# Scatters of routed tokens issued one body later, in slots 1 to 33 in place of 72 to 101

**Trace summary.** The page is one execution under the profiler, slowest core; times in us unless marked ns, Lnnn a source line. Parts: engine busy times, 40 slices in busy tenths (PEclk is TensorE's granted clock), DMA queues, the critical chain, the costliest instruction groups (busy, mean ns, idle before and its releaser), DMA issues.

```text
span 1685.5 us, 33288 instructions
## 1 busy us (share of the span) xinstructions
PE 1500.6 (89%) x10648; PEld 1172.7 (70%) x10648; DVE 1063.0 (63%) x3397; ACT 746.1 (44%) x1560; POOL 833.9 (49%) x928
## 2 busy tenths in 40 slices
PE   6698998898898898887988878899999999999997
PEld 5375575564564654653754436889999999999997
DVE  3466778588478588586686752755555565555553
ACT  1126646455365365364465452433333333333332
POOL 5315435645545555457357342365555545445444
PEclk9679999999799899999999878999999999999999
DMA  3624546636536447455456783455555555564561
GB/s 112 159 50 114 143 110 168 148 103 172 127 106 172 119 124 174 116 153 146 113 143 160 227 233 115 146 177 199 184 203 177 171 204 175 167 207 161 166 207 31
DMA packets 167548, 256.24 MB, mean 152 GB/s; under 512 B 31060, under 2 KB 98574, under 8 KB 167376
## 3 DMA queue, kind: packets, MB, share of 16 engines
q1 hardware_dynamic: 108816, 166.66, 34.3%
q10 hardware_dynamic: 34944, 50.34, 10.3%
q0 software_dynamic: 23616, 37.12, 7.8%
HBM read 173.92 MB, written 75.29 MB: 148 GB/s over the span
## 4 chain that ended last, share of the span: by engine, by line
PE 59%; issue 13%; DVE 10%; POOL 6%; DMA 5%; ACT 4%; SPq 3%; ACTq 0%; DVEq 0%; POOLq 0%
PE yb L1556 14%; PE l1b L1540 14%; PE pab L1376 9%; PE pvb L1488 7%; PE mxb L1444 6%; PE stb L1463 5%; POOL xs L708 3%; DVE unused L1065 3%; DMA qst<-negp 2%; PE pab L1424 2%; DMA spare<-spare 1%; PE rb L1505 1%; ACT hf L974 1%; DVE mxp L1068 1%; ACT parts L941 1%
## 5 line engine op out<-in xcount | busy, mean ns | idle before, releaser
L867 ACT ACTIVATE prob<-stb 124x496 f32<-124x496 f32 (+2 forms) x832 | 398.1, 505 | 380.4 <-PE stb L1463 362.0
L1065 DVE CUSTOM_DVE_ANT_0 unused<-mxb,mask_row 124x372 bf16<-124x372 f32 (+4 forms) x768 | 352.1, 483 | 76.4 <-PE mxb L1444 73.6
L1444 PE MATMUL mxb<-kst,qst 96*124 96x372 bf16 (+4 forms) x1024 | 308.2, 334 | 60.9 <-DVE mxp L1065 36.9
L1556 PE MATMUL yb<-w2p,hp 128*128 x2448 | 334.3, 282 | 12.6 <-DVE yo L1331 12.6
L1540 PE MATMUL l1b<-x2T,w1s 128*128 128x384 f32 x1632 | 338.5, 343 | 1.2 <-DVE x2T L1285 1.2
L1463 PE MATMUL stb<-qst,kst 99*124 99x372 bf16 (+4 forms) x1024 | 306.3, 333 | 36.3 <-DMA qst<-negp 17.9
L1556 PEld LDWEIGHTS yb<-w2p,hp 128*128 128x128 f32 x2448 | 319.7, 189 | 23.2 <-issue 23.1
L974 ACT ACTIVATE hf<-l1b,b1c 128x384 f32<-128x384 f32 x272 | 158.1, 581 | 345.8 <-PE l1b L1540 340.5
L1540 PEld LDWEIGHTS l1b<-x2T,w1s 128*128 128x128 f32 x1632 | 276.4, 190 | 1.6 <-DVE x2T L1285 1.6
L719 POOL TENSOR_SCALAR_AFFINE_SELECT prob<-prob 124x496 f32<-124x496 f32 x192 | 118.3, 624 | 283.1 <-ACT prob L867 282.2
L1317 DVE CAST hp<-hf 128x384 fp32r<-128x384 f32 x272 | 106.4, 391 | 231.6 <-ACT hf L974 226.1
(11 more groups left out here) (182 smaller groups left out, 1553.4 us busy)
## 6 DMA issues: line engine op xcount, KB each, us to landing
w1s<-ws SPq DMA_DIRECT2D x34, 2048.0 KB, 8.9
qk_s<-parts SPq DMA_DIRECT2D x64, 279.0 KB, 4.0
xg<-xs SPq DMA_DIRECT2D x34, 396.0 KB, 8.0
kst<-qk_s SPq DMA_DIRECT2D x32, 279.0 KB, 3.8
qst<-qk_s SPq DMA_DIRECT2D x32, 279.0 KB, 5.3
wraw<-in_w_all ACTq DMA_DIRECT2D x32, 256.0 KB, 3.9
ws<-whi ACTq DMA_DIRECT2D x32, 256.0 KB
ws<-wlo ACTq DMA_DIRECT2D x32, 256.0 KB
```

Source lines behind the costliest of these rows:

```text
L867: act.activation(dst, src, ACT.Exp, scale=DH ** -0.5).then_inc(exp_done, 1)
L1065: done = dve.tensor_tensor_reduce(out=unused[:, n % 2, e * w:(e + 1) * w], in0=src, in1=mask_row[:, T - w:T], scale=1.0, scalar=-3.0e38, o ...
L1444: done = nc.tensor.matmul(out, qst[g % NG][0:ROWS, h + e, TT * i:TT * i + TT], kst[g % NG][0:ROWS, h + e, k0:k0 + w], start=True, stop=True)
L1556: done = nc.tensor.matmul(yb[i][:, 0:D], hp[x][:, n % HPB, 128 * i:128 * i + 128], w2p[w][:, bass.ds(owners[t], 1), m, :], start=(m == 0 a ...
```

**Starting point.**

- median of three runs: 1686.62 us (1682.33 to 1688.77)
- the profiled execution: 1687.18 us, of which 1685.5 us span
- TensorE busy: 1500.6 us, 89%
- VectorE busy: 1063.0 us, 63%
- GpSimd busy: 833.9 us, 49%
- ScalarE busy: 746.1 us, 44%
- mean granted TensorE clock: 0.950

**Computes.**

```
h = concat(x[0:744], x[3:747], x[6:750]) @ W.T + b            # 744 x 256 ("tok")
h = h + attention(layernorm(h))      # 16 heads of 16, causal, softmax
xf = layernorm(h); logits = xf @ wr + br                      # 4 experts
gates, idx = softmax(top2(logits))
y[e] = gelu(xf @ w1[e] + b1[e]) @ w2[e] + b2[e]
out = h + sum over the two chosen e of gate * (y[e] - c[e] + sum(c))   # c[e] = gelu(b1[e]) @ w2[e] + b2[e]
```

**Change tried.** The twelve scatters of a batch leave slots 72 to 101 of the body that routes it. Bodies 2 to 7 issue the scatters of the batch that the body before has routed, as `late_scatter` events in slots 1 to 33. The last body also keeps its own twelve, in slots 72 to 94 as before, and the batch routed in the ending is scattered there as before. The first scatter waits for the row and place counts of the batch that it belongs to. The computation is the same.

```diff
-        for i, s in enumerate((72, 74, 77, 79, 82, 85, 87, 90, 92, 95, 98, 101)):
-            put(72 + 2 * i if last else s, "scatter", i)
+        for i, s in enumerate((1, 3, 6, 9, 13, 15, 18, 21, 24, 27, 30, 33)):
+            put(s, "late_scatter", i)
+            if last:
+                put(72 + 2 * i, "scatter", i)
...
-                    if kind == "scatter":
+                    if kind == "scatter" or kind == "late_scatter" and b >= 2:
+                        routed = b if kind == "scatter" else b - 1
                         if n == 0:
-                            pool.wait_ge(xrow_ready, b * NT)
-                            pool.wait_ge(place_step, b * PLACE_STEPS)
+                            pool.wait_ge(xrow_ready, routed * NT)
+                            pool.wait_ge(place_step, routed * PLACE_STEPS)
                         k, i = divmod(n, NT)
                         pool.indirect_dma_start(
```

**Estimate beforehand.** GpSimd was taken to bound the tails of bodies 1 to 6, masks queuing behind scatters. 52.5 - 20.5 - 1.3 - 0.3 - 0.5 = 29.9 us off 1687.2 gave 1657, range 1640 to 1678.

**Effect.** The edit saved 1.5% of the run time.

The changed kernel takes 1660.3 us (median of four runs, 1656.3 to 1666.8), beside 1684.5 (1682.3 to 1688.8, four runs) before: a ratio of 0.985, with a 95% interval of 0.981 to 0.988. It is 24 us faster. The forecast was 1657, in a range of 1640 to 1678. The profiled execution is the slowest of the four, 1666.8 us, so its stages add up to 20.4 us of gain and not to 24.

The account below looks back on a forecast made before the run.

Parts of the forecast that it names:

- Tails: Bodies 1 to 6, slot 72 to the next body: without scatters each falls to body 0's 25.9 us, gaining 44.3 us.
- rival D: Tails stretched by VectorE's routing steps or the loads, which stay; only the front's charge is left: 1710 us, chance 0.06.
- Openings that suffered from the tail: Slots 0 to 72 of bodies 2 to 6, longer than body 1's after scatters just ahead: 8.2 us gained.
- Stall at slot 11: Bodies 2 to 6: three scatters delay GpSimd's split of x; TensorE idles some 2.5 us before the token matmul, 2.1 net.
- Clock, 2.0 us a body: First 16 slots of bodies 2 to 6: the gap leaves TensorE partly at half speed, costing 2.0 us, bounds nothing and 2.7.
- Rival A: Split of x in time, or (second half) clock stays 1.00 after the gap: 1647 with stall alone, 1635 to 1637; chance 0.16.
- the charge: Stall plus clock loss at the front of bodies 2 to 6: 4.1 us a body, five times, 20.5 us (10.5 to 24).
- The other nine scatters: Late scatters behind the first three of a body fall into GpSimd's idle time, descriptor-space waits included: cost zero.
- rival B: ScalarE waits at slot 39 for scatter landings, 2.2 us in six bodies, 13 in all: 1665 to 1678 us, chance 0.15.
- rival C: Contention: fold and reciprocal's copies out and back each land 4.8 us later; 1680 to 1690 us, no change, chance 0.07.
- Body 7, 2.1 us: Late scatters' cost in body 7: 1.3 us for the reciprocal, 0.3 for the scale, 0.5 for the xrow landing wait.
- the 1.2 us to spare: Slot 39: the last late scatter, issued at slot 33, lands at 253.4 and xrow is written at 254.62, in body 1's times.

Follow-up runs that it names:

- experiment 1: The changed kernel with late scatters at slots 9 to 33, none ahead of GpSimd's split of x (slots 2 to 8): 1651.5 us, ratio 0.980 to the kernel before.
- experiment 6: The changed kernel with two late scatters ahead of the split of x (slots 1, 3, then 9 to 33) in place of three: 1649.8 us, ratio 0.982.
- Experiment 2: The changed kernel, but the batch routed in body 6 is scattered in body 6's own tail, so body 7 has no late scatters: 1662.8 us, ratio 0.987.
- experiment 5: The changed kernel with six scatters of a batch in its own body's slots 74 to 99, six in the next body's slots 10 to 30: 1665.2 us, ratio 0.991.
- Experiment 4: The changed kernel with late scatters behind the split of x (slots 9 to 33), in body 7 earlier at slots 1 to 24: 1646.4 us, ratio 0.977.
- experiment 8: Experiment 4 with body 7's last weight store moved from slot 41 to 46 and its small loads from 50 to 58: 1644.7 us, ratio 0.979.

**Why the prediction was right, and where it was not.**

The balance of bodies 1 to 6 came out as forecast. One term, body 7's, was far too small. That the time lies only 3 us from 1657 is in part luck: the gain by the medians is 24.2 us, not 29.9, and the prediction subtracted from an execution of 1687.2 us, 2.7 above the median of the four. In the profiles the gain is 9.5 us short: 6.1 are body 7's, 4.6 lie in the front, body 0 and the ending, and the tails gave 1.2 more.

- **Tails, 44.3 us.** 45.5 were measured. All six fell to body 0's length; with that rival D (the routing or the loads) is out. The size came from comparing with body 0, so it holds whatever the way. The way that the prediction told, masks behind scatters, is 21.1 us of it; 11.8 are the late copies of the row maxima, and 12.6 the clock, which it counted at the next body's start alone. (The 24.3 us that it reads at a clock of 1.00 is body 1's, at 0.98.)
- **Openings that suffered from the tail, 8.2 us.** They can't be read off alone in the changed kernel, since the new gap lies in the same slots. In experiment 1 the openings without that gap take 20.2 to 21.5 us, against up to 22.7 before, but over slots 0 to 71 its bodies 2 to 6 still lose 5.5 us against body 1, so the 8.2 can't be shown as one sum.
- **Stall at slot 11, 2.5 us, 2.1 of it net.** The five gaps are 2.56, 2.66, 2.65, 2.65 and 2.44 us. In the two bodies whose clock stayed at 1.00 the opening is 2.3 us longer than body 1's. The sum of GpSimd's queue (three times 1.58 us, less 1.25 idle) was right to 0.2 us, and experiments 1 and 6 show that it is the queue: gaps of none, one and two and a half us for none, two and three scatters ahead.
- **Clock, 2.0 us a body.** A mean clock of 0.93, 1.00, 0.87, 0.93 and 1.00 over these openings is 3.4, 0, 6.6, 3.4 and 0 us at half speed (twice the missing share of the stretch). Less the stall, these bodies lost 1.9, 0, 2.9, 1.7 and 0 us to it, a mean of 1.3. It was taken as certain and came in three bodies of five, after gaps of one length. Rival A's second half is what the other two show. Experiment 2 leaves these slots as they are: its gaps of 2.43 to 2.66 us cost clock in two bodies of five. The price had been read from gaps at another place, the body's first score matmul. There clock was lost after each of the three gaps before (2.39 to 2.96 us), and after all five of experiment 5, which are shorter. So the length of a gap alone did not settle it. Together, the charge was 18.0 us in these slots, of 20.5 forecast; experiment 1 got 15.0 back.
- **The other nine scatters, 0.** Bodies 2 to 6 lost 21.2 us in slots 0 to 71 against body 1's 84.0, and 18.0 of it in slots 0 to 15. Of the other 3.2 us, 2.1 are in body 6 alone (mean clock 0.97 in slots 16 to 71); the others lost 0.1 to 0.5. The waits for descriptor space hit no one, as forecast.
- **Late landings (rival B).** In bodies 2 to 6 ScalarE waited less than 0.1 us to write xrow, but by little: it was free 6.4 to 6.6 us after the last scatter's start, and that scatter landed in 5.0 to 6.5. The Trainium skill's fit for one DMA ("DMA: Bandwidth & Descriptors", the anatomy of one DMA) would make it 2.3 us, an estimate; the least measured is 4.1, and in body 7 the wait is real.
- **The reciprocal's round trip (rival C).** In bodies 2 to 6 the copy back is issued 1.4 to 2.7 us after the copy out, in body 1 1.4 us; the 1.3 us of the prediction is the upper end. Nothing in these bodies waits for it.
- **Body 7, 2.1 us.** This is the step that failed. It was priced as three small waits: 1.3 for the reciprocal (0.93 measured), 0.3 for the scale, 0.5 for the landing. The landing wait was 4.0 us: the 1.2 us to spare had been worked out in body 1's times, and body 7's slots are shorter (71 us for 72 of them before, beside 84). ScalarE was free 3.3 us after the last scatter's start, and that scatter took 7.2 to land. What was not priced at all are the weight loads, which land in 6.8 us in place of 5.4, and the clock: of the 6.9 us in slots 0 to 71, 3.7 are TensorE's busy time at 0.85 in place of 0.90, and 3.2 are idle. The prediction had asked for body 7 within 3 us of before; it is 8.2 longer. Experiment 2 puts the late scatters' part in slots 0 to 71 at 3.8 us. Experiment 4 takes the landing wait away and gets a wait for the split weights in its place, and experiment 8 takes that away too and has the stretch at 71.9 us, most of it by the clock. In experiment 6 the landing wait is 4.5 us and the stretch 75.7 at a clock of 0.89. So the waits alone don't set its length, and what sets the clock there, the scatters or the single execution, stays open: that stretch took from 71.2 to 74.3 us without late scatters, and body 7's last part varies by some 3 us.

**What to carry to other kernels.**

Work that only issues transfers still fills an in-order queue: count its instructions in every stage that it is moved to, and put it behind the last instruction of that queue that another engine is waiting for. Slack that was read in one stage does not hold in a shorter one (body 7). A stage with slack in its engines may have none in its transfers, and taking one wait away there showed the next one. Before putting a difference down to a wait, compare TensorE's busy time and its clock: in body 7, half of the difference or more went with the clock. Half a move kept the transfers at both places and gained less than the whole one.

**What the runs showed of the hardware.**

- GpSimd's indirect scatters of 124 rows wait for space after a fixed number in flight: at every fifteenth with 8192 bytes of descriptor space, at every seventh with 4096. The wait ended 0.72 to 0.73 us after the landing of the scatter just before it. In the bodies it was up to 6.1 us with 8192 bytes, and 2.8 to 9.6 with 4096.
- TensorE gaps of 2.43 to 2.66 us ahead of the token matmul cost clock in five of ten bodies (the changed kernel and experiment 2), gaps of 0.8 to 1.05 us there in none of five. Gaps of 1.18 to 2.15 us at the body's first score matmul cost clock in all five of experiment 5.
